# First attention of a four-layer kernel: the turned row maxima move into the rotation of the score banks, and their split to the end of the same step

**Trace summary.** The page is one execution under the profiler, slowest core; times in us unless marked ns, Lnnn a source line. Parts: engine busy times, 40 slices in busy tenths (PEclk is TensorE's granted clock), DMA queues, the critical chain, the costliest instruction groups (busy, mean ns, idle before and its releaser), DMA issues. The chain is left out here.

```text
span 3364.2 us, 60173 instructions
## 1 busy us (share of the span) xinstructions
PE 2884.9 (86%) x19160; PEld 2148.3 (64%) x19160; DVE 2157.9 (64%) x5261; ACT 1813.7 (54%) x3453; POOL 1626.0 (48%) x1752
## 2 busy tenths in 40 slices
PE   5999999999996676399999949999999999996586
PEld 4677777767764555299999934555555555555575
DVE  4666676676764444544444428888888888873576
ACT  2555555555553333166666635666666666662154
POOL 5455464554633777768888861112112212113557
PEclk9999999999997888699999969999999999995598
DMA  4655656556543666678888854232332331213452
GB/s 103 122 98 126 118 101 134 96 130 111 105 84 101 204 200 203 213 136 144 142 146 145 143 116 90 73 88 68 78 89 65 82 89 45 64 28 122 159 143 76
DMA packets 271532, 385.04 MB, mean 114 GB/s; under 512 B 36478, under 2 KB 218239, under 8 KB 262016
## 3 DMA queue, kind: packets, MB, share of 16 engines
q1 hardware_dynamic: 213248, 292.27, 37.3%
q0 software_dynamic: 57984, 88.91, 13.2%
HBM read 197.54 MB, written 180.88 MB: 112 GB/s over the span
## 5 line engine op out<-in xcount | busy, mean ns | idle before, releaser
L532 ACT ACTIVATE l_probs<-l_ps_exp 128x512 f32<-128x512 f32 (+1 forms) x1792 | 943.2, 570 | 641.1 <-PE l_ps_exp L386 637.9
L363 PE MATMUL l_ps_max<-l_k_stack,l_q_stack 126*128 126x512 f32 (+3 forms) x2048 | 755.3, 388 | 44.8 <-DMA l_k_stack<-l_k_stacked 21.9
L738 DVE TENSOR_REDUCE l_row_max<-l_ps_max 128x1 f32<-128x512 f32 x1024 | 661.6, 682 | 131.9 <-PE l_ps_max L363 125.6
L386 PE MATMUL l_ps_exp<-l_q_stack,l_k_stack 128*128 128x512 f32 (+3 forms) x2048 | 698.2, 383 | 10.9 <-ACT l_probs L532 10.3
L363 PEld LDWEIGHTS l_ps_max<-l_k_stack,l_q_stack 126*128 126x128 f32 x2048 | 396.3, 194 | 186.7 <-DVE l_row_max L738 88.2
L410 PE MATMUL l_ps_o<-l_probs,l_v_ones 128*32 128x512 f32 (+3 forms) x4096 | 466.8, 528 | 23.8 <-POOL l_probs L790 11.7
L2161 POOL DMA_INDIRECT x_sum<-e_y_tile,e_x_tile x272 | 422.6, 1554 | 120.1 <-issue 74.1
L386 PEld LDWEIGHTS l_ps_exp<-l_q_stack,l_k_stack 128*128 128x128 f32 x2048 | 371.9, 192 | 131.8 <-ACT l_probs L532 62.8
L790 POOL TENSOR_SCALAR_AFFINE_SELECT l_probs<-l_probs 128x384 f32<-128x384 f32 (+1 forms) x512 | 197.5, 410 | 334.4 <-ACT l_probs L532 334.4
L1912 POOL DMA_INDIRECT e_sorted_rows<-e_x_rows,e_positions x256 | 277.1, 1082 | 99.8 <-issue 76.5
L752 DVE TENSOR_REDUCE l_row_max<-l_ps_max 128x1 f32<-128x384 f32 (+1 forms) x512 | 302.5, 613 | 2.6 <-PE l_ps_max L366 2.2
(11 more groups left out here) (322 smaller groups left out, 6644.0 us busy)
## 6 DMA issues: line engine op xcount, KB each, us to landing
l_q_stack<-l_q_stacked SPq DMA_DIRECT2D x384, 128.0 KB, 4.9
e_x_tile<-e_sorted_rows SPq DMA_DIRECT2D x272, 138.0 KB
l_q_stacked<-l_q_parts SPq DMA_DIRECT2D x32, 1024.0 KB, 4.8
l_k_stack<-l_k_stacked SPq DMA_DIRECT2D x192, 128.0 KB, 7.3
l_x_terms<-x_sum SPq DMA_DIRECT2D x48, 512.0 KB, 6.0
l_k_stacked<-l_k_parts SPq DMA_DIRECT2D x16, 1024.0 KB, 4.7
e_x_tile<-e_sorted_rows SPq DMA_DIRECT2D x72, 132.0 KB, 2.2
l_x_to_turn<-x SPq DMA_DIRECT2D x16, 512.0 KB, 4.6
```

The lines of the kernel that those rows point to most:

```text
L363: mm = pe.matmul(m_ps[:, m_bank(("max", n)), col:col + w], qs[0:MAX_ROW, hm, qb * P:(qb + 1) * P], kr, start=True, stop=not causal)
L386: mm = pe.matmul(e_ps[:, e_bank(s, bk), col:col + w], kr, qs[:, s, q0:S], start=True, stop=True)
L532: act.activation(probs[:, g % 2, j, c * S:c * S + width[c]], e_ps[:, e_bank(s, c), 0:width[c]], ACT.Exp, scale=SCALE).then_inc(e_exped, 1)
L738: dve.tensor_reduce(col, m_ps[:, m_bank(("max", n)), :], AX.X, ALU.max).then_inc(m_reduced, 1)
```

**Old kernel.**

- time, median of 3 runs: 3359.66 us (3359.52 to 3360.98)
- profiled execution: its own time, span: 3365.93 us, 3364.2 us
- mean granted TensorE clock: 0.928
- 300 to 600 us: TensorE busy, VectorE busy, ScalarE busy: 280.78, 208.76, 173.66 us
- 300 to 600 us: granted clock, DMA share: 1.00, 0.59
- K of a batch written to HBM (`l_k_stacked<-l_k_parts`), x16, 1024.0 KB, issue to landing: 4.7 us
- a stack load of K (`l_k_stack<-l_k_stacked`), x192, 128.0 KB, issue to landing: 7.3 us

**Task.**

```python
B, S, _ = x.shape                      # 16, 512, 256; 16 heads of 16
qkv = jnp.einsum('bsi,oi->bso', x, w_qkv) + b_qkv
q, k, v = (qkv[0], qkv[1], qkv[2])     # after reshape to (3, B, H, S, d)
q = _rope(q, cos, sin)
k = _rope(k, cos, sin)
scores = jnp.einsum('bhqd,bhkd->bhqk', q, k) * scale
scores = jnp.where(causal, scores, jnp.finfo(jnp.float32).min)
ex = jnp.exp(scores - jnp.max(scores, axis=-1, keepdims=True))
attn = ex / (jnp.sum(ex, axis=-1, keepdims=True) + 1e-08)
o = jnp.einsum('bhqk,bhkd->bhqd', attn, v)
out = jnp.einsum('bsi,oi->bso', o, w_out) + b_out
...
x = _layernorm(x + out)
```

**Patch.** In the causal layer a group's turn takes a place in the rotation of the three score banks, behind the three parts of the step's head, and no longer uses `x1`. TensorE waits for that bank instead. VectorE splits the turned maxima after its last reduction of the same step, where before it did so in the next step, between `other_work` of query block 1 and the reduction that follows. What the first use of `x1` waits for in batches up to 0 is set to match. The second attention takes the same order as before.

```diff
+            in_front = NM if causal else 2
+            bank_uses += [("max", (bm * H + hm) * NM + part) for part in parts_here if part < in_front]
-            if not causal and s % GH == MAX_AT and exists(bt):
+            if s % GH == MAX_AT and exists(bt):
                 bank_uses.append(("turn", bt * GROUPS + gt))
-            bank_uses += [("max", (bm * H + hm) * NM + part) for part in parts_here if part >= 2]
+            bank_uses += [("max", (bm * H + hm) * NM + part) for part in parts_here if part >= in_front]
...
-            if isinstance(b, int) and b <= 0:
-                return x0, (mx_split, b + 1)
+            if b <= 0:
+                return x0, (o_normed, 0)
...
-                                    if causal:
-                                        ps = bank("x1", (mx_split, bt * GROUPS + gt + 1))
-                                    else:
-                                        at(pe, *m_emptied(("turn", bt * GROUPS + gt)))
-                                        ps = m_ps[:, m_bank(("turn", bt * GROUPS + gt)), :]
+                                    use = ("turn", bt * GROUPS + gt)
+                                    at(pe, *m_emptied(use))
+                                    ps = m_ps[:, m_bank(use), :]
...
-                        mt = (x1_ps[:, 0, :] if causal else m_ps[:, m_bank(("turn", G)), :])[0:GH * TB, 0:P]
+                        mt = m_ps[0:GH * TB, m_bank(("turn", G)), 0:P]
...
-                        if causal and qb == 1 and s % GH == MAX_AT:
-                            split_maxima(*next_group(b, g))
...
                                     dve.tensor_reduce(col, m_ps[:, m_bank(("max", n)), 0:(qb + 1) * P], AX.X, ALU.max).then_inc(m_reduced, 1)
+                            if causal and qb == TB - 1 and s % GH == MAX_AT:
+                                split_maxima(*next_group(b, s // GH))
```

More of the change, by code:

```diff
@@ L188, in attention_layer @@
             parts_here = range(NM) if exists(bm) else ()
-            bank_uses += [("max", (bm * H + hm) * NM + part) for part in parts_here if part < 2]
+            in_front = NM if causal else 2
+            bank_uses += [("max", (bm * H + hm) * NM + part) for part in parts_here if part < in_front]
             bt, gt = next_group(b, s // GH)
-            if not causal and s % GH == MAX_AT and exists(bt):
+            if s % GH == MAX_AT and exists(bt):
                 bank_uses.append(("turn", bt * GROUPS + gt))
-            bank_uses += [("max", (bm * H + hm) * NM + part) for part in parts_here if part >= 2]
+            bank_uses += [("max", (bm * H + hm) * NM + part) for part in parts_here if part >= in_front]
     place_of = {use: i for i, use in enumerate(bank_uses)}
```

**Effect.** Run time stayed within half a per cent, up by 0.23%.

The kernel became slower: 3366.54 us, median of 13 runs (3361.94 to 3373.93), against 3359.66 us (13 runs, 3356.5 to 3363.63). The ratio is 1.0023, with a 95% interval of 1.0016 to 1.0031.

What follows compares the result with a forecast made beforehand. TensorE was taken to set the pace in the first attention, busy 280.78 of 300 us. From 3359.7 us, minus 17 for stack waits, plus 9 and 3 for the bank at steps 1 and 9: about 3354 us, between 3346 and 3363.

Steps and rivals of the forecast that it cites:

- the price of the bank: Score bank after each turn comes free only with VectorE's split: 9 us at step 1 plus 3 us at step 9.
- the early split frees the stack loads: Next batch's stack loads, queued behind the step-5 split, start two microseconds earlier, covering TensorE's 1.1 us wait a batch.
- the gain of 17 us: TensorE's waits for K and Q stacks at a batch's head 0, 1.1 us a batch, go: about 17 us less.
- the price at step 9: With stacks early, TensorE runs closer behind VectorE and meets the same bank: 0 to 0.4 us a batch, say 3.
- the price at step 1: TensorE already waits there; the bank comes free 0.55 us later in each of 16 batches, 9 us.
- The strongest rival named: K's write or load traffic, not the split, holds the stacks; only bank costs remain, near 3369 us; slower, chance 0.10.

**Why the prediction was wrong.**

The forecast was 3354 us, as 3360 - 17 + 9 + 3, in a range from 3346 to 3363; it came to 3366.54, and "slower" had a chance of 0.10. The step that failed is the price of the bank, put at 9 + 3 = 12 us. With the split moved early and the turns left in the old bank the kernel took 3338.20 us against 3360.43, 22 us less; with the turns in the rotation as well, it is slower than before. By the two ratios (0.9940 and 1.0023) the rotation costs about 28 us. Of these the steady batches show 15: 0.50 us a batch at step 1, about as forecast, and 0.50 us at step 9, where the sum had 3 us in all. In the traces the rest lies in the batches in which the granted clock falls (3.0 us) and ahead of the third write of K, while the pipeline fills (7.5 us); the sum had nothing for either.

**The main cause.** The turned maxima now hold one of the three score banks until VectorE has split them, so each of TensorE's three parts of the next step waits for one use later: the last for the split and not for a reduction. Before, TensorE's last score matmul of step 2 started 0.05 us behind the last reduction; now it starts 0.05 us behind the split, which ends 0.51 us after that reduction. That costs 0.50 us a batch at step 1 and 0.50 us at step 9, and the early split earns only 0.44 us: 59.90 + 0.50 + 0.50 - 0.44 = 60.46 us, which is the batch measured after. Over 15 batches between 16 writes that is 8.4 us, where the medians differ by 6.9 us. With the turns in the rotation and the split late the kernel took 3376.09 us (ratio 1.0055), so it is not the early split that costs.

**Right: the early split frees the stack loads.** The loads were to start two microseconds sooner and end the wait of 1.1 us a batch. They started 2.1 us sooner, and the waits for the stacks fell from 16.9 to 1.2 us.

**Near in size by luck: the gain of 17 us.** The sum took the whole mean wait of 1.1 us a batch as gain. But a wait that goes away is worth only what the next one leaves. VectorE's chain at step 9 starts when ScalarE delivers the output's high part, 17.2 us behind K's write before and after alike, and does not move with the stacks. With the split early and the turns in the old bank, TensorE came to step 9 0.98 us sooner and had 0.51 us of it left at step 11, against a batch of before of 59.99 us; the steady batch fell from 59.90 to 59.46 us, 0.44 us, or 6.6 us in 15 batches. That the whole kernel gained 22 us has other grounds, which the forecast did not name: in the traces 7.5 us come from batches of before that were longer than the steady one, and 7.4 us lie ahead of the third write of K, while the pipeline fills.

**Wrong: the price at step 9.** It was put at 0 to 0.4 us a batch, 3 us in all. With the turns of steps 5, 9 and 13 in the rotation and that of step 1 in the old bank, the batch rose from 59.46 to 59.96 us, 0.50 us, or 7.5 us in 15 batches: TensorE came to step 9 0.97 us sooner and was level with before by step 11. The forecast does not name the 0.68 us subtraction of the turned input, which stands in VectorE's order there ahead of the last reduction. With that subtraction moved behind the split, the batch of the change went from 60.46 to 59.85 us.

**Right in the steady batch: the price at step 1.** It was put at 0.55 us a batch, 9 us in all; with step 1's turn alone in the rotation the batch rose by 0.50 us, from 59.46 to 59.96. The whole kernel paid more: 3367.40 against 3338.20 us, 29 us, of which the steady batches make 7.5.

**Left out: the clock.** In some batches a wait of TensorE is followed by a granted clock of 0.5, and the batch is 1.5 us longer or more. In the trace before, the three falls from 150 to 960 us come behind the stack waits of step 9; after, the two come behind step 1. With step 1's turn alone in the rotation there were 8, and the kernel took 3367.40 us, though its steady batch is the same 59.96 us as that of the kernel with the other three turns in the rotation, which had none and took 3345.69 us (ratios 1.0028 and 0.9974). Batches with the same waits and no fall stand in both of these traces (5 of 13 batches with step 1's turn alone, 11 of 13 after), so what picks a batch is not shown. The clock's rule is told in the Trainium skill, "TensorE: Matmul & The Clock Gate", section "Part 1: The HAM clock gate": activity releases the throttle and a lack of it brings it back, with 1.2 and 2.4 GHz as its two levels. The trace agrees in the levels, 0.5 and 1.00 of full speed. How many falls an execution has varies, and those of the runs without a trace can't be counted; so how the 6.9 us divide between steady batches and falls stays open.

**The strongest rival named,** that K's write or the load traffic and not the split holds the stacks (3369 us), came near in time for another reason: the stacks did come sooner, by 2.1 us.

The Trainium skill, "Perfetto Trace Analysis", section "Matmuls", advises that independent groups of matmuls rotate through different PSUM banks, so that evacuation overlaps the next group. Here the rotation gave no such overlap for the turn: its bank was evacuated at 530.74 us and rewritten at 530.79, so TensorE stood behind the evacuation.

**What to carry to other kernels.**

Before a small result joins a rotation of banks, look at who frees its bank and when: each of the next writes then waits for a later use than before, and the slowest evacuation sets one of them. When a wait on a DMA goes away, follow the other engine's order over the next step, every instruction in it, to see where the next wait stands: here TensorE kept 0.51 us of the 0.98 us by which it came sooner. And put two parts of a change into two runs: here one part alone made the kernel 0.6% faster, and together they made it slower.

**What was not expected of the hardware.**

Two kernels with the same steady batch of 59.96 us took 3367.40 and 3345.69 us (1.0028 and 0.9974 of before, run beside each). In one of them TensorE takes 0.5 us longer from step 1 to step 3, and there the granted clock fell in 8 of the 13 batches traced, for 1.5 us each (61.45 against 59.96 us). Without that delay no fall came behind step 1, before or in the two kernels that keep step 1's turn in the old bank with the early split. As the five other batches have the same delay, it goes with the falls but does not settle which batch has one.

TensorE's busy time from 150 to 950 us rose from 746.91 to 757.61 us with 5654 and 5652 matmuls, though no work was added:

```profile
150.00:950.00 800.00, 757.61 (x5652) 566.81 (x5651) 551.27 (x1265) 457.50 (x871) 417.34 (x644) 1.00 0.59 114
```

Short waits lie inside the modelled rows and do not show as idle: the first score matmul of step 10 starts 0.35 us behind the row ahead of it (528.75 and 529.10), where before it was 0.20 us (526.80 and 527.00), and no wait is listed. The Trainium skill, "Perfetto Trace Analysis", section "Tensor Engine Instruction (MATMUL, LD_WEIGHTS)", says that the end of such a row is estimated from its size and not observed. So the start of each step, set against the same step of the other kernel, told more here than the list of waits.
